# Cross attentions: normalization ahead of the projections as scale and shift on ScalarE, shift from GpSimd

## The diff under test

z of the cross attentions is written as x * rstd + (-mean * rstd) by four ScalarE activations per group, in slot 2 behind the copy of the value rows, where VectorE had four tensor_scalar in slot 2. GpSimd makes the shift -mean * rstd with two more small operations behind rstd. VectorE's statistics now wait until ScalarE has written z of the group before. The first two groups' z stand at the head of ScalarE's list.

```diff
--- before.py
+++ after.py
@@ -2337,6 +2337,7 @@
         rsum_done, o_done = ph.sem("rsum"), ph.sem("o")
         o_turned, o_t_done, projected = ph.sem("o_turned"), ph.sem("o_t"), ph.sem("projected")
         proj_out = ph.sem("proj_out")
+        z_shift, shift_half, shift_done = ph.sb("z_shift", [P, G]), ph.sem("shift_half"), ph.sem("shift")
         mask = mask_of(ph, chip)
         tail = after(ph, chip, bias)
         joined = joins(ph, chip)
@@ -2385,6 +2386,14 @@
                 route.pool_setup(pool)
                 parts = G * joined.picks.K if joins is not AsItIs else 0
 
+                def rstd(i):
+                    reuse(pool, z_done, i * G)
+                    ln.pool_rstd(pool, i)
+                    pool.wait_ge(ln.rstd_done, i + 1)
+                    pool.tensor_tensor(z_shift[:, :], ln.mv[:, :, 0], ln.rstd[:, :], ALU.mult).then_inc(shift_half, 1)
+                    pool.wait_ge(shift_half, i + 1)
+                    pool.tensor_scalar(z_shift[:, :], z_shift[:, :], -1.0, None, ALU.mult).then_inc(shift_done, 1)
+
                 def gather(i, which):
                     joined.pool_gather(pool, i, range(which * parts // G, (which + 1) * parts // G))
 
@@ -2393,7 +2402,7 @@
                     if s == 0:
                         group(i - 2, lambda g: tail.pool_rstd(pool, g))
                     if s == 1:
-                        group(i + 2, lambda g: ln.pool_rstd(pool, g))
+                        group(i + 2, rstd)
                         group(i - 1, lambda g: tail.pool_residual(pool, g, z[:, g % R], proj_out))
                     if s == 2:
                         group(i - 2, lambda g: tail.pool(pool, g))
@@ -2403,7 +2412,7 @@
                     for which in range(G):
                         gather(i, which)
                     if i < 2:
-                        ln.pool_rstd(pool, i)
+                        rstd(i)
                 over_tiles(slot)
 
             @block.tensor
@@ -2550,6 +2559,14 @@
                     reuse(act, q_made, i)
                     act.activation(z_t[:, :], bank[7][:, :], ACT.Identity).then_inc(z_t_done, 1)
 
+                def apply(i):
+                    act.wait_ge(shift_done, i + 1)
+                    reuse(act, z_turned, i - R + 1)
+                    tail.z_free(act, i - R + 1)
+                    for t in range(G):
+                        act.activation(z[:, i % R, t, :], x_all[:, i * G + t, :], ACT.Identity, bias=z_shift[:, t:t + 1],
+                                       scale=ln.rstd[:, t:t + 1]).then_inc(z_done, 1)
+
                 def k_parts(i, which):
                     if which.start == 0:
                         act.wait_ge(k_made, i + 1)
@@ -2604,7 +2621,10 @@
                         group(i - 1, o_out)
                     if s == 2:
                         group(i + 1, value_rows)
+                        group(i + 2, apply)
                     route.scalar(act, i, s)
+                apply(0)
+                apply(1)
                 z_out(0)
                 k_parts(0, range(0, J))
                 q_parts(0)
@@ -2630,12 +2650,8 @@
 
                 def stats(i):
                     joined.ready(v, i)
+                    reuse(v, z_done, i * G)
                     ln.vector_stats(v, i, lambda t: x_all[:, i * G + t, :])
-
-                def apply(i):
-                    reuse(v, z_turned, i - R + 1)
-                    tail.z_free(v, i - R + 1)
-                    ln.vector_apply(v, i, lambda t: x_all[:, i * G + t, :], z[:, i % R], z_done)
 
                 def shift(n):
                     raw = chip.scores[:, n % 2].rearrange("p (j k) -> p j k", k=S)
@@ -2672,7 +2688,6 @@
                         group(i + 2, stats)
                     if s == 2:
                         group(i - 2, lambda g: tail.vector(v, g, out[:, g % 2], tanh_g))
-                        group(i + 2, apply)
                     if s == 3:
                         group(i, normalize, 0)
                         group(i + 3, lambda g: joined.vector(v, g))
@@ -2681,7 +2696,6 @@
                 for i in range(2):
                     joined.vector(v, i)
                     stats(i)
-                    apply(i)
                 joined.vector(v, 2)
                 shift(0)
                 over_tiles(slot)
```

## The program it belongs to

```python
def _layernorm(x, axis=-1, eps=1e-05):
    m = jnp.mean(x, axis=axis, keepdims=True)
    v = jnp.var(x, axis=axis, keepdims=True)
    return (x - m) / jnp.sqrt(v + eps)

x = x + jnp.tanh(g_xattn[2]) * _L2_xattn_ref(_layernorm(x), ctx_1024, ctx_1024, mask, ...)
...
x = x + jnp.tanh(g_xattn[3]) * _L3_xattn_ref(_layernorm(x), ctx_1024, mask_BxS2, ...)

# both, 16 heads of 8, 64 queries on 64 keys per batch row:
q, k, v = z @ Wq + bq, ctx @ Wk + bk, ctx @ Wv + bv
attn = softmax(q @ k.T / sqrt(8) + mask)      # per head
out  = (attn @ v) @ Wo + bo
# layer 3 adds z as residual and normalizes: _layernorm(z + out, ln1_g, ln1_b)
```

## Where the time went without the edit

| | before |
|---|---|
| time, median of 3 | 2945.57 us (2940.37 to 2951.12) |
| the profiled execution | 2942.5 us, span 2940.7 us |
| PE busy | 2274.8 us (77%) |
| DVE busy | 1834.9 us (62%) |
| ACT busy | 1195.6 us (41%) |
| POOL busy | 1169.2 us (40%) |
| 2400 to 2540 us, in layer 3's attention (140 us) | PE 114.86, DVE 108.47, ACT 84.39, POOL 85.43 us, granted clock 0.94 |
| 1480 to 1600 us, in layer 2's attention (120 us) | PE 96.50, DVE 84.59, ACT 58.13, POOL 48.97 us, granted clock 0.82 |
| z on DVE (L212), both attentions | x128, median 343 ns, first at 1340.7, last at 2580.8 us |

### One profiled run, no edit

The page is one execution under the profiler, slowest core; times in us unless marked ns, Lnnn a source line. Parts: engine busy times, 40 slices in busy tenths (PEclk is TensorE's granted clock), DMA queues, the critical chain, the costliest instruction groups (busy, mean ns, idle before and its releaser), DMA issues. The chain is left out here.

```text
span 2940.7 us, 59647 instructions
## 1 busy us (share of the span) xinstructions
PE 2274.8 (77%) x20218; PEld 1763.4 (60%) x20218; DVE 1834.9 (62%) x5797; ACT 1195.6 (41%) x2400; POOL 1169.2 (40%) x1364
## 2 busy tenths in 40 slices
PE   4788799597639999984887775099964888869676
PEld 1455522386628888872665554099962655658665
DVE  7688577688756666664876666200023777864588
ACT  1666244244313333323654452034422555645232
POOL 4455178423451111113334434523325565435611
PEclk6888799688759999997987786599986999989888
DMA  7200011422010000002111100122221111000001
GB/s 207 91 15 20 33 40 51 132 73 59 22 51 23 25 25 24 24 27 92 29 29 30 32 25 24 44 65 71 72 65 42 34 35 35 25 11 1 7 22 36
DMA packets 153438, 129.78 MB, mean 44 GB/s; under 512 B 18996, under 2 KB 131390, under 8 KB 152392
## 3 DMA queue, kind: packets, MB, share of 16 engines
q1 hardware_dynamic: 130120, 92.31, 10.5%
q0 software_dynamic: 12288, 25.45, 2.9%
q10 hardware_dynamic: 10752, 8.39, 0.9%
HBM read 79.99 MB, written 46.10 MB: 43 GB/s over the span
## 5 line engine op out<-in xcount | busy, mean ns | idle before, releaser
L1822 PE MATMUL scores<-l1ffn_x_t,l1ffn_w 128*128 128x256 f32 x888 | 230.4, 383 | 0.0
L1787 POOL COPY l1ffn_w<-l_w_ahead 128x1032 f32 x74 | 75.2, 1046 | 347.1 <-DVE l1ffn_hid L1895 339.3
L1910 DVE SCALAR_TENSOR_TENSOR l1ffn_acc<-bank,l1ffn_xs,l1ffn_acc 128x128 f32<-128x128 f32 x518 | 157.9, 346 | 71.5 <-PE bank L1834 66.2
L2644 DVE TENSOR_REDUCE l_top<-scores 128x16 f32<-128x1024 f32 x128 | 155.3, 1213 | 60.8 <-DMA l1mix_ctx<-in_ctx 40.5
L2576 ACT ACTIVATE l_probs_t<-bank 128x512 f32<-128x512 f32 x256 | 140.1, 596 | 118.2 <-PE bank L237 112.5
L1834 PEld LDWEIGHTS bank<-l_w_ahead,l1ffn_hid 128*128 128x128 f32 x1184 | 178.6, 191 | 15.0 <-issue 0.3
L1834 PE MATMUL bank<-l_w_ahead,l1ffn_hid 128*128 x1184 | 179.7, 275 | 0.1
L2504 PE MATMUL bank<-l_v_blocks,l_probs_t 128*64 128x18 f32 x4096 | 157.9, 222 | 22.9 <-issue 21.0
L3023 DVE COPY l2ffn_y<-bank 128x512 f32<-128x512 f32 x34 | 23.5, 691 | 242.4 <-PE bank L2928 242.4
L2504 PEld LDWEIGHTS bank<-l_v_blocks,l_probs_t 128*64 128x64 f32 x4096 | 146.6, 152 | 38.6 <-issue 35.1
L237 PEld LDWEIGHTS bank<-ident,l_probs 128*128 128x128 f32 x1024 | 133.9, 157 | 57.1 <-issue 42.7
(11 more groups left out here) (497 smaller groups left out, 5846.3 us busy)
## 6 DMA issues: line engine op xcount, KB each, us to landing
l2ffn_xs<-scratch_l_in SPq DMA_DIRECT2D x136, 64.0 KB, 1.8
scratch_l_out<-l2ffn_y SPq DMA_DIRECT2D x34, 256.0 KB, 2.3
x_all<-scratch_x SPq DMA_DIRECT2D x32, 256.0 KB, 4.1
l_ctx_t<-in_ctx_t SPq DMA_DIRECT2D x32, 256.0 KB
l_w_ahead<-in_l_w SPq DMA_DIRECT2D x3, 2048.0 KB, 12.9
l1ffn_xs<-scratch_l_in SPq DMA_DIRECT2D x37, 136.0 KB, 2.2
scratch_l_out<-l1ffn_acc SPq DMA_DIRECT2D x37, 128.0 KB, 1.8
x_all<-in_x SPq DMA_DIRECT2D x16, 256.0 KB, 5.8
```

What stands on the lines that cost most here:

```text
L1822: mm = pe.matmul(bank[1 + m % HB][:, part * TP:(part + 1) * TP], w13[:, j % WR, k, c:c + P], x_t[:, j % 2], start=True, stop=True)
L1910: v.scalar_tensor_tensor(out=acc[:, j % 2, t, :], in0=bank[5 + p % 2][:, c:c + D], scalar=xs[:, j % RING, t, D + e:D + e + 1], in1=acc[:, ...
L2644: v.tensor_reduce(peak, raw, AX.X, ALU.max).then_inc(topped, 1)
```

## Forecast, written ahead of the run

It took the limit to change between TensorE and VectorE with the slot of the group. About 4 us back in layer 2, about 1.5 us lost per prologue and a few tenths in some groups sum near zero: 2945 us, range 2931 to 2963.

## Timing with the edit

The edit hardly moved the run time (+0.3%).

The changed kernel takes 2952.14 us (median of 34 runs, 2939.43 to 2970.08); the kernel before took 2942.74 us in its 34 runs beside them. The ratio is 1.003, with a 95% interval of 1.0019 to 1.004: slower by about 9 us, clear of the noise. One of the 34 runs of the kernel before, of 3113.22 us, was a slow one and is left out of the ratio. The profiled execution took 2955.9 us, its span is 2954.1 us.

The account below looks back on a forecast made before the run.

Parts of the forecast that it names:

- the two prologues lose about 1.5 us each: Heads of the two cross attentions, before the steady groups: a loss of about 1.5 us in each.
- The strongest rival of the prediction: Slot 3, 32 groups: about 0.7 us of 1.9 us stays on the path, 22 us, 2967 us; slower by over 0.3%: 0.29.
- where the prediction said: Before slot 0: idle time of 1.44 us on ScalarE and 2.35 us on TensorE just absorbs the late exponential.
- VectorE's wait for the value products: Slot 2: the removed 1.12 us mostly lengthens this 1.61 us wait to about 2.7 us, worth nothing there.
- the 1.1 us per group: VectorE's four removed operations in slot 2, 1.12 us per group; TensorE limits that slot, so worth nothing there.
- 1.9 us: ScalarE's four added activations per group, at 482 ns each, between the value rows and slot 3's exponential.

## Review

### Why the prediction was wrong

**Main cause.** The kernel became slower, by 0.3% (2952.14 against 2942.74 us, interval of the ratio 1.0019 to 1.004), because of the order of ScalarE's list at the head of each attention: z of group 1 was put ahead of everything that ScalarE does for group 0 once its z is written. z of group 1 needs gathered rows that arrive about 17 us after those of group 0. With only this entry moved back, behind the copies of group 0, and all moved work left on ScalarE and GpSimd, the kernel took 2935.79 us, ratio 0.9972 (0.9953 to 0.9992). With z left on VectorE and only a wait for z of group 1 put at the head of ScalarE's list, it took 2958.18 us, ratio 1.0055 (1.0036 to 1.0074). By these ratios, of 2943 us: the order costs 16 us (11 to 22), the rest of the change gives back 8 us (2 to 14), together 8 us slower; the changed kernel's ratio of 1.003 is 9 us.

**The step that failed.** The prediction forecast no change to speak of, and in its sum the heads stood with one term: "the two prologues lose about 1.5 us each". It gives no working for it. As the cost of the moved operations alone the size is right: for one group they are 4 x 0.48 us on ScalarE against 1.33 us on VectorE, plus two of about 0.23 us on GpSimd, about 1.1 us, and with the order mended the first shifted scores came 1.1 and 0.9 us later than before. The term left out the new order. With it, the keys of group 1 came 12.2 us late in layer 3 and 4.7 us in layer 2, and the order alone cost 16 us of the kernel's time, where the prediction had 3 us for both heads. Before, VectorE waited for group 1's rows while ScalarE served group 0; the changed list makes ScalarE do VectorE's waiting. The traces show it in one row each: the transposed z of group 0 leaves PSUM at 2220.53 us before and at 2237.20 us after, in layer 3, although z of group 0 starts at 2217.91 and 2218.49 us. The Trainium skill has the rule for it: "ScalarE/VectorE/GpSimdE queues are strict FIFO" (PSUM — Partial Sum Buffer, section Engine vs sequencer instructions). The trace agrees: ScalarE sat idle for 15.51 us, and for all but the first 1.2 us of them the transposes of group 0 lay ready in PSUM.

**Why 17 us of delay cost 12 to 15.** In layer 3 the keys of group 0 start 16.6 us later. When ScalarE reaches the keys of group 1, 12.2 us are left (62.79 against 50.55 us from VectorE's first join of gathered rows to x), since the kernel before stands idle there too: VectorE 12.31 us ahead of 2263.21 us, ScalarE 11.17 us ahead of 2263.25 us; VectorE's last subtraction of the row maximum is 13.1 us late in the changed kernel's trace and 14.5 us with the wait alone. The four traces without the wait for group 1 end there within 5.3 us of each other. In layer 2, where a group gathers 4 times and not 8, the rows of group 1 come 10 us after those of group 0 and the first subtraction 4.7 us later. That trace had it back at the end of the attention, the one with the wait alone kept 3.4 us; the six traces spread over 7 us at that point, so what is left of the delay in layer 2 isn't shown.

**The strongest rival of the prediction was wrong too.** It said 0.7 us of ScalarE's activations would stay on the path in every group, 2967 us in all. Four activations of the same form added to the kernel before, in the same place and for nothing, gave 2941.00 us, ratio 0.9992 (0.9972 to 1.0011): they are absorbed. They are absorbed where the prediction said: TensorE had waited 2.35 us for VectorE ahead of slot 0; now it waits 1.05 and 0.38 us for ScalarE in slot 3, and 0.24 us for VectorE at slot 0.

**What it missed in a steady group.** It had the group's length unchanged and VectorE's wait for the value products grow from 1.61 to about 2.7 us. In a steady group of the changed kernel that wait is 1.03 us, and the next group takes 22.0 us, where the kernel before takes 23.2 to 23.9 us for each of nine groups in the middle of layer 3. The largest part of it is slot 0, the first of a group's four tiles: 5.4 us at a granted TensorE clock of 1.00 of full speed behind the short wait, against 7.2 us at 0.76 behind 2.35 us of waiting. The prediction had no term for the clock. The traces show wait and clock side by side; no run varied them alone.

**What was right.** Taking VectorE's writes of z away without replacement gave 2939.34 us, ratio 0.9988 (0.9972 to 1.0004): the 1.1 us per group lay nearly all in idle time, as VectorE's wait of 1.61 us for the value products behind them had suggested. A size was off without harm: four activations in a row span 1.65 us, not 1.9 us, because neighbours overlap. The Trainium skill gives for one with scale and bias as pointers 186 ns + 2 x 93 ns + 0.833 ns per element of a row, and 93 ns of overlap between neighbours (ScalarE: Activation LUTs, section What ACT_TABLE_LOAD costs). An estimate from these figures is 479 ns for one and 1.64 us for four; the trace has a median of 478 ns and 1.65 us.

**What stays open.** The change with its order mended is faster than the kernel before by 0.28%, and the two halves measured alone add up to 0.2% (ScalarE's load 0.08%, VectorE's relief 0.12%, neither clear of zero). So the gain exists with the order mended, but its make-up isn't shown: the profiled execution of that kernel took 2944.47 us, at the slow side of its runs (2924.13 to 2952.75), and its trace doesn't hold the gain. It shows two things that cancel. Of nine groups in the middle of layer 3 (the fourth to the twelfth), six take 22.0 to 23.4 us and three take 25.3 to 25.6 us, 212.1 us in all; in the kernel before the same nine take 23.2 to 23.9 us each, also 212.1 us. In each of the three long ones VectorE stands still for about 2.1 us behind the finished value products in slot 3, and the next slot 0 begins behind a TensorE wait of about 3 us and takes 6.6 to 7.2 us again. Why it stands still there was not tried.

### What to carry to other kernels

When work moves to another engine, the wait that it had moves along, and everything behind it in the new engine's list waits too. Read the unrolled head of a pipeline by itself: an entry that needs group 1's data belongs behind all that the engine can do for group 0, even if on the old engine the same two entries stood side by side. And read a removed wait for what it does to TensorE's clock: a group here got shorter although the work taken away lay in idle time. A sum of durations per group says nothing about it; the rows to look at are the first entries of the receiving engine in each stage and the time at which each one's input arrives.

### What was not expected of the hardware

At the head of layer 3 all engines but GpSimd stand still until shortly after GpSimd's run of gathers. Busy time in a stretch of the kernel before (us from the span's start, length, then PE, PEld, DVE, ACT, POOL; PE clock, DMA share, GB/s), with VectorE's next row:

```profile
2257.00:2263.00 6.00, 0.00 (x0) 0.00 (x0) 0.00 (x0) 0.00 (x0) 2.16 (x3) 0.74 0.13 33
2263.21 1.22 DVE L2644 TENSOR_REDUCE l_top<-scores 128x16 f32<-128x1024 f32 x1 [12.31 <-DMA l1mix_ctx<-in_ctx]
```

and of the changed kernel:

```profile
2250.00:2264.00 14.00, 0.00 (x0) 0.00 (x0) 0.00 (x0) 0.00 (x0) 8.26 (x9) 0.50 0.18 47
```

In the changed kernel TensorE has the value rows of group 0 done at 2249.3 us, yet ScalarE copies them only at 2264.15 us. The row names a transfer of layer 1's rows as what ended this, which can't be the reason: in the program this copy waits for TensorE's value rows and for no transfer. What fits is the end of the gathers: in layer 3 the last one's issue ends at 2259.8, 2260.7, 2260.9 and 2263.4 us in four traces (before, after, the wait alone, the order mended), and the first engine stirs again at 2263.2, 2264.2, 2264.3 and 2266.9 us, always 3.4 to 3.5 us later. In the two other traces it is the same. Why an engine whose input is ready stands still there was not tried; that the gathers cause it isn't shown. It bears on what the delay costs: what isn't done before the stretch without work, is done after it.
